# Output weights requested ahead of the state store and of the accumulator exchanges

**Profile.** The page is one execution under the profiler, slowest core; times in us unless marked ns, Lnnn a source line. Parts: engine busy times, 40 slices in busy tenths (PEclk is TensorE's granted clock), DMA queues, the critical chain, the costliest instruction groups (busy, mean ns, idle before and its releaser), DMA issues.

```text
span 3126.6 us, 52841 instructions
## 1 busy us (share of the span) xinstructions
PE 3002.6 (96%) x17668; PEld 1515.1 (48%) x17668; DVE 2398.0 (77%) x4138; ACT 2031.0 (65%) x3579; POOL 342.7 (11%) x406
## 2 busy tenths in 40 slices
PE   6996999999999999999999799999999999999997
PEld 3553445544545454544545344454545454544553
DVE  5663687887878787878878587887878787878876
ACT  2112576776767676767767576777767676767665
POOL 0000011110111111111111011111111111111111
PEclk8998999999999999999999999999999999999999
DMA  4322321212222221212134321212222221212112
GB/s 158 141 102 77 121 91 54 74 57 77 72 80 73 80 73 53 92 40 91 57 107 153 113 85 55 75 62 77 73 80 73 80 79 52 87 55 80 59 53 85
DMA packets 74831, 253.77 MB, mean 81 GB/s; under 512 B 8577, under 2 KB 13953, under 8 KB 73857
## 3 DMA queue, kind: packets, MB, share of 16 engines
q1 hardware_dynamic: 56064, 182.56, 16.9%
q10 hardware_dynamic: 18432, 67.12, 6.5%
HBM read 219.04 MB, written 30.61 MB: 80 GB/s over the span
## 4 chain that ended last, share of the span: by engine, by line
PE 82%; issue 4%; DVE 2%; ACT 1%; DMA 1%; DVEq 0%; POOL 0%; SPq 0%; ACTq 0%; POOLq 0%
PE m_ps L1217 78%; PE m_ps L1254 2%; PE m_ps L1263 2%; DVE m_conv L1015 1%; DVE m_g L1131 0%; PE m_ps L1281 0%; ACT m_dec L798 0%; ACT m_zT L779 0%; DMA stage_w<-in_w_out 0%; DVE m_y L1125 0%; ACT m_dec L804 0%; DVE m_conv L1011 0%; DMA out<-m_acc 0%; ACT L804 0%; DMA m_dec<-la_scratch 0%
## 5 line engine op out<-in xcount | busy, mean ns | idle before, releaser
L1217 PE MATMUL m_ps<-xn_hl,W_hl 128*128 128x512 f16 x4608 | 1056.9, 382 | 47.3 <-ACT m_raw L710 17.4
L1217 PE MATMUL m_ps<-W_hl,m_zT 128*128 128x512 f16 x3072 | 709.9, 381 | 10.1 <-DVE m_zT L1032 8.7
L1217 PEld LDWEIGHTS m_ps<-xn_hl,W_hl 128*128 128x128 f16 x4608 | 444.6, 98 | 530.8 <-issue 62.5
L1217 PE MATMUL m_ps<-W_hl,xn_hl 128*128 128x512 f16 x3072 | 698.7, 379 | 0.0
L1217 PEld LDWEIGHTS m_ps<-W_hl,m_zT 128*128 128x128 f16 x3072 | 301.1, 98 | 377.2 <-DVE m_zT L1032 10.8
L1015 DVE SCALAR_TENSOR_TENSOR m_conv<-m_raw,m_cwg,m_conv 128x512 f32<-128x512 f32 x576 | 433.0, 752 | 22.1
L1217 PEld LDWEIGHTS m_ps<-W_hl,xn_hl 128*128 128x128 f16 x3072 | 295.0, 98 | 319.7
L798 ACT ACTIVATE m_dec<-m_dec,m_rec 128x128 f32<-128x128 f32 x1024 | 316.3, 387 | 14.1 <-DMA m_dec<-la_scratch 13.5
L1085 DVE SCALAR_TENSOR_TENSOR m_acc<-m_ps,m_norms,m_acc 128x512 f32<-128x512 f32 x256 | 191.6, 749 | 138.2 <-PE m_ps L1217 133.9
L964 POOL TENSOR_TENSOR m_wx<-m_dtx,m_rec 128x512 f32<-128x512 f32 x128 | 133.7, 1044 | 1311.3 <-DVE m_dtx L1038 1287.2
L419 PE MATMUL p_ps<-W_hl,xn_hl 128*128 128x512 f16 (+1 forms) x1152 | 213.8, 344 | 15.8 <-DVE W_hl L307 15.4
(11 more groups left out here) (129 smaller groups left out, 3803.8 us busy)
## 6 DMA issues: line engine op xcount, KB each, us to landing
stage_w<-in_w_proj SPq DMA_DIRECT2D x160, 512.0 KB, 3.4
m_dec<-la_scratch ACTq DMA_DIRECT2D x128, 512.0 KB, 3.7
stage_w<-in_w_out SPq DMA_DIRECT2D x64, 512.0 KB, 4.6
p_xrow<-in_x SPq DMA_DIRECT2D x16, 512.0 KB, 4.4
part_scratch<-p_orow SPq DMA_DIRECT2D x16, 512.0 KB, 2.9
m_acc<-part_scratch SPq DMA_DIRECT2D x4, 2048.0 KB, 9.4
out<-m_acc SPq DMA_DIRECT2D x4, 2048.0 KB, 7.3
stage_w<-in_w_base SPq DMA_DIRECT2D x8, 512.0 KB, 3.9
```

The source lines that it names most:

```text
L1217: last = nc.tensor.matmul(out, lhs(a), rhs(b), start=first and n == 0, stop=stop and n == 2)
```

**Old kernel.**

| what | before |
| --- | --- |
| time, median of 3 runs (lowest to highest) | 3118.82 us (3118.54 to 3123.98) |
| the profiled execution: its time; its span | 3128.38 us; 3126.6 us |
| PE busy; DVE; ACT; POOL | 3002.6 us (96%); 2398.0; 2031.0; 342.7 |
| chain that ended last: PE; issue; DMA | 82%; 4%; 1% |
| DMA over the span | 253.77 MB, mean 81 GB/s |
| output weights, one slot of 512 KB: issue to landing | 4.6 us (median) |
| accumulator store; load, 2 MB each: issue to landing | 7.3 us; 9.4 us (median) |

**Task.**

```python
proj = einsum('bld,pd->blp', x_norm, in_proj_w)      # gate, x, B, C, dt
xBC = silu(conv4(proj_xBC))                          # causal, 4 taps
def step(state, inp):                                # scan over time, per head
    state = state * dA_t + dtx_t * B_t
    y_t = einsum('bhpn,bhn->bhp', state, C_t)
y = group_rms_norm(ys + x * D) * norm_weight * silu(gate)
out = x + einsum('bli,di->bld', y, out_proj_w) + ffn(x_norm)
```

**Patch.** The order of SyncE's requests.

Only SyncE's program changes. In every step but the last, the first three output slots of the next step are requested behind the last projection slot, ahead of the state store; the fourth follows the second record. At the half (end of step 7), the three requests stand ahead of the exchange of the first accumulator, the fourth ahead of the exchange of the second; the state store and the second activation load change their places among them. No byte more or less is moved.

```diff
             def step(j, f, g):
                 gnext = 0 if isinstance(g, int) else g + 1
-                ahead = not (isinstance(j, int) and j == STEPS - 1)
-                stream(j, g, gnext, 0, XT)
-                if ahead:
-                    stream(j, g, gnext, XT, XT + NCT)
-                    record_in(0, j + 1)
...
-                    stream(j, g, gnext, XT + NCT, NSTREAM)
+                stream(j, g, gnext, XT, XT + NCT)
+                record_in(0, j + 1)
...
+                stream(j, g, gnext, XT + NCT, NSTREAM)
+                stream(j + 1, gnext, gnext, 0, RING)
                 at_least(sp, st_done, 8 * (j + 1))
                 sp.dma_start(d["state"][...], state[:]).then_inc(state_stored, 16)
-                if ahead:
-                    record_in(1, j + 1)
-
+                record_in(1, j + 1)
+                stream(j + 1, gnext, gnext, RING, XT)
+
+            stream(0, 0, 0, 0, XT)
             for f in range(2):
...
                 if f == 0:
-                    stream(j, G - 1, 0, 0, XT)
...
                     sp.dma_start(state_in[:], d["state"][0]).then_inc(state_full, 16)
+                    stream(j, G - 1, 0, XT + NCT, NSTREAM)
                     at_least(sp, proj_done, NU * (2 * j + 2))
                     sp.dma_start(xn[:, 1]..., d["xn"][1]).then_inc(xn_full[1], 16)
-                    stream(j, G - 1, 0, XT + NCT, NSTREAM)
+                    stream(j + 1, 0, 0, 0, RING)
                     at_least(sp, acc_done, 2 * (8 * j + NC))
                     sp.dma_start(out_view[0, 0], acc[:, 0]).then_inc(acc_stored[0], 16)
+                    at_least(sp, st_done, 8 * (j + 1))
+                    sp.dma_start(d["state"][G - 1], state[:]).then_inc(state_stored, 16)
                     at_least(sp, acc_stored[0], 16)
                     sp.dma_start(acc[:, 0], acc_view[1, 0]).then_inc(acc_full[0], 16)
-                    at_least(sp, st_done, 8 * (j + 1))
-                    sp.dma_start(d["state"][G - 1], state[:]).then_inc(state_stored, 16)
                     record_in(1, j + 1)
+                    stream(j + 1, 0, 0, RING, XT)
                     at_least(sp, acc_done, 2 * (8 * j + 8))
                     sp.dma_start(out_view[0, 1], acc[:, 1]).then_inc(acc_stored[1], 16)
                     at_least(sp, acc_stored[1], 16)
                     sp.dma_start(acc[:, 1], acc_view[1, 1]).then_inc(acc_full[1], 16)
                 else:
-                    stream(j, G - 1, 0, 0, XT)
                     at_least(sp, st_done, 8 * (j + 1))
```

More of the change, by code:

```diff
@@ L630, in step @@
                 gnext = 0 if isinstance(g, int) else g + 1
-                ahead = not (isinstance(j, int) and j == STEPS - 1)
-                stream(j, g, gnext, 0, XT)
-                if ahead:
-                    stream(j, g, gnext, XT, XT + NCT)
-                    record_in(0, j + 1)
[L636 to L639, removed]
-                    stream(j, g, gnext, XT + NCT, NSTREAM)
+                stream(j, g, gnext, XT, XT + NCT)
+                record_in(0, j + 1)
+                at_least(sp, st_done, 8 * j + 1)
+                if f == 1:
+                    at_least(sp, state_stored, 16 * G)
+                sp.dma_start(state_in[:], d["state"][bass.ds(gnext, 1), :, :].rearrange("a p c -> p (a c)")).then_inc(state_full, 16)
+                stream(j, g, gnext, XT + NCT, NSTREAM)
+                stream(j + 1, gnext, gnext, 0, RING)
                 at_least(sp, st_done, 8 * (j + 1))
                 sp.dma_start(d["state"][bass.ds(g, 1), :, :].rearrange("a p c -> p (a c)"), state[:]).then_inc(state_stored, 16)
-                if ahead:
-                    record_in(1, j + 1)
+                record_in(1, j + 1)
+                stream(j + 1, gnext, gnext, RING, XT)
+            stream(0, 0, 0, 0, XT)
             for f in range(2):
@@ L658, in _ @@
                     at_least(sp, st_done, 8 * j + 1)
-                    at_least(sp, state_stored, 16 * (j + 1 - G + 0) if j + 1 - G > 0 else 16)
+                    at_least(sp, state_stored, 16)
                     sp.dma_start(state_in[:], d["state"][0]).then_inc(state_full, 16)
+                    stream(j, G - 1, 0, XT + NCT, NSTREAM)
                     at_least(sp, proj_done, NU * (2 * j + 2))
                     sp.dma_start(xn[:, 1].rearrange("p k h t -> p (k h t)"), d["xn"][1]).then_inc(xn_full[1], 16)
-                    stream(j, G - 1, 0, XT + NCT, NSTREAM)
+                    stream(j + 1, 0, 0, 0, RING)
                     at_least(sp, acc_done, 2 * (8 * j + NC))
                     sp.dma_start(out_view[0, 0], acc[:, 0]).then_inc(acc_stored[0], 16)
+                    at_least(sp, st_done, 8 * (j + 1))
+                    sp.dma_start(d["state"][G - 1], state[:]).then_inc(state_stored, 16)
                     at_least(sp, acc_stored[0], 16)
                     sp.dma_start(acc[:, 0], acc_view[1, 0]).then_inc(acc_full[0], 16)
-                    at_least(sp, st_done, 8 * (j + 1))
-                    sp.dma_start(d["state"][G - 1], state[:]).then_inc(state_stored, 16)
                     record_in(1, j + 1)
+                    stream(j + 1, 0, 0, RING, XT)
                     at_least(sp, acc_done, 2 * (8 * j + 8))
```

**Effect.** Faster: a run takes 1.1% less time than it did.

The changed kernel takes 3085.15 us (median; 3082.86 to 3087.82) against 3120.4 us before (the median with a fourth execution; the forecast started from 3118.8), a ratio of 0.9886 with a 95% interval of 0.9869 to 0.9903: faster by about 35 us (30 to 41).

What follows compares the result with a forecast made beforehand. The prediction took TensorE, busy for 96% of the span, to bound the kernel, so only its standstills could be won: 3118.8 - 15 (the half) - 7 (step boundaries) = 3097 us, with a range of 3086 to 3106.

Steps and rivals of the forecast that it cites:

- half of the 2.0 us, at seven boundaries: 7 us: Step boundaries, first half: moving the weights' burst away wins half the 174.5 against 172.5 us step difference, 7 us.
- The half: 15 us forecast: At the half, requesting three of four output-weight slots in chunk 5 removes almost all TensorE's 15.3 us wait: 15 us.
- The feared loss: Chunks 5 and 6: moved 1.5 MB meets decay rows and code loading, 2 us per step over 15 steps, 3134 us.

**Why the prediction was too small.**

**The main cause: VectorE's restart at the loop boundary.** At each of 13 loop boundaries VectorE stands still after its last instruction of a step, waiting for nothing that the profile names. With the old order, 1.5 MB of weights crossed the DMA engines just then at 12 of them, and the standstill took 6.65 us there on average; with the new order it takes 4.9 us. TensorE can bear about 5.1 us of it, so it waited 1.58 us at each of the 12 before and no longer waits after: 18.9 us of the gain. At the 13th, at the half, no burst fell in the old order either, and the standstill was 4.8 us already then. Three times in the profiled execution before, the pause was followed by a slower clock, which cost 1.7 us twice and 2.9 us once (51 matmuls in 8.38, 8.36 and 9.58 us instead of 6.69): 6 us more. Together that is 25 of the 26 us that the traces show for the looped steps. The profiled execution before (3128.38 us) is slower than the median, so the medians show somewhat less. With the new order in the looped steps alone the kernel took 3100.4 us against 3123.39 us, 23 us less.

That traffic as such is the cause was shown by adding to the changed kernel a burst of the same size, in the old place, that no engine reads or waits for: 3101.75 us instead of 3085.15 us (14 us more by the ratios to the kernel before), with a standstill of 6.3 us again. What the traffic holds up is code. The standstill has two stretches behind the branch, and in each of them, at all 13 boundaries of all six kernels (the two above and four variants), exactly one packet of 8 KB starts on the profile's instruction queue 14; VectorE goes on 1.26 to 1.51 us behind its end. The first stretch is 2.8 us on average with or without the burst. In the second, at the 12 boundaries, the packet starts 0.53 us after the stretch begins with the new order and 2.25 us after it with the old one, 1.7 us later, and that is what the standstill grew by. The trace does not say for which engine a packet of code is; that these are VectorE's is read from the times, which fit in all 156 stretches.

The Trainium skill, "Runtime: NRT & Kernel Launch", section "Instruction fetch mechanics", says that a taken branch to code outside what the engine holds must fetch it by DMA before it can go on. The 4.9 us at each jump back, with the DMA engines almost idle and a packet of code in each stretch, agree with that. That other traffic lengthens the fetch is what the runs here show.

**The step that failed: "half of the 2.0 us, at seven boundaries: 7 us".** The forecast read steps of 174.5 us in the first half and 172.5 us in the second, put the difference down to the weights' burst at the boundary, and counted half of it at seven boundaries. It had the mechanism, and mis-sized this term; it measured 23 us with the looped steps changed alone. Two readings went wrong. First, the second half's steps (172.5 us) were taken as undisturbed, because the DMA engines were only 9% busy from 2114 to 2121 us. That stretch ended too early: in the kernel before, the burst came just behind it, as its busy time in stretches of 2 us shows (length, busy us of PE, PE's weight loads, VectorE, ScalarE and GpSimd, granted clock, DMA share, GB/s):

```profile
2120.00:2122.00 2.00, 2.00 (x12) 0.99 (x10) 0.00 (x0) 1.98 (x3) 0.00 (x0) 1.00 0.61 193
2122.00:2124.00 2.00, 2.00 (x13) 1.05 (x11) 0.00 (x0) 1.00 (x2) 0.00 (x0) 1.00 0.98 381
```

at 381 GB/s, while VectorE still stood (0.00 us busy; it restarted at 2124.14 us). So the six boundaries there lost too, 1.03 us of TensorE's waiting each against 2.1 us in the first half, and the floor was 171.5 us. The halves differed for two other reasons, of about 1 us a step each: SyncE's requests came about 0.2 us later after VectorE's last instruction in the second half, and the three falls of the clock lay in the first. Second, the halving had no row behind it; the whole difference of the first half, 174.8 to 171.4 us a step in the traces, was to be had.

**The half: 15 us forecast, 14.0 us in the trace.** This term was TensorE's wait for output weights that were requested behind the accumulators. The step across the half went from 189.88 to 175.86 us. The wait of 15.3 us for the weights went as foreseen, but that the sum came so near is partly luck, since two things that were not foreseen nearly cancel. The slower clock behind that wait went too, and gave 2.8 us more (78 matmuls in 15.14 us before, 12.36 us at full clock). Against that, the reload of the first accumulator, now in chunk 7, meets TensorE's own jump back: its pause there grew from 1.27 to 3.8 us, and 12 matmuls behind it took 4.21 us instead of 2.76, at a lower clock: 4.0 us lost. In four of the six kernels that reload is in flight at the jump, and TensorE's branch took 6.1 to 6.7 us there; in the other two, the kernel before among them, it was issued almost 50 us earlier, and the branch took 3.8 and 3.9 us.

**The parts do not simply add.** With the half changed alone the kernel won only about 5 us (3118.74 against 3123.39 us), although the step across the half became 12.5 us shorter, because the steps of the second half became 8.3 us longer in its trace: there VectorE's standstill was 7.3 us on average against 6.1 us before, and TensorE's waits for VectorE were 13.2 us against 6.2 us. The requests for weights came about 0.2 us earlier after VectorE's last instruction there; why they did was not isolated.

**The feared loss did not come.** The strongest way to the other side was that the moved weights meet the decay rows and the code loading of chunks 5 and 6, at 2 us a step. The steps after take 171.5 us, and ScalarE's waits for decay rows are 15.2 us in all against 13.5 us. The danger was real elsewhere: with the burst held back until VectorE had restarted, these waits rose to 60.0 us, and the kernel took 3109.02 us although the restart was short.

**What to carry to other kernels.**

Where engines run in loops, look at what the DMA queues carry just when an engine jumps back, and put bulk transfers elsewhere, even if nobody waits for them. Size such a loss from the engine's standstill against the slack that the bounding engine has, and choose the stretch so that it holds the whole burst. Requests that wait behind a store, load or exchange in one queue take over its waits; give those that are needed first the earlier place, but away from other short transfers on which an engine depends.

**What was not expected of the hardware.**

- Traffic that no engine waits for cost 14 to 17 us, since 1.5 MB at a jump back lengthened VectorE's standstill from 4.9 to 6.3 us.
- A packet of 8 KB of code, whose own transfer takes 0.3 to 0.6 us, started 2.25 us into the second stretch of VectorE's standstill when 1.5 MB of other traffic was under way, and 0.53 us into it without (averages of 12 boundaries).
- A pause of about 2 us of TensorE was followed by a granted clock of 0.64 and then 0.51 in the two stretches of 2 us behind it at one boundary. After a pause of almost 2 us at another, 892.7 to 894.6 us in the kernel before, the clock stayed at 1.00.
- The same burst of weights gave standstills of 6.1 us on average when its first request came 2.0 us after VectorE's last instruction, 7.0 us at 1.7 to 1.8 us and 7.8 us at 1.4 us (24 boundaries of two kernels).
